# A hybrid Mamba, MLP and stream-mixing layer: bank, order, buffers and adds at the end of its second phase

## What was changed

- Block 15's streams are transposed into `b_up[0]` and copied to a free place in `up_raw`, so the two blocks of the last tile share neither bank nor copy; the planned times of both change.
- In all tiles the logits are read 0.8 us later in the planner's clock (last tile 1.6 us later). In the last tile the chain is planned 0.3 us and not 2.2 us after the exps, and the branch input (`x_pre`) goes into the list that is served behind the chains.
- Blocks 10 to 12: GpSimd issues each of the four adds as a DMA with accumulation, and VectorE waits for the last.
- Blocks 14 and 15: `mix` lies in `up_raw`; their shares are made 12 rounds before the chain ends; two of the four products get buffers in `up_raw`; the first-layer value x1 is restored in `xs` by ScalarE, and VectorE does the normalising and the last sum.
- Block 14's share is made by ScalarE (16 and not 20 VectorE steps).

```diff
-            BEAT, SHORT = 4.4, 2.95
+            BEAT, SHORT, ADD, LOGITS = 4.4, 2.95, 4.2, 1.4
+            def tr_of(b):
+                return tr[:, :] if b < NBLK - 1 else up_raw[:, 4, :]
+            def tr_bank(b):
+                return b_tr if b < NBLK - 1 else b_up[0]
+            LATE = (NBLK - 2, NBLK - 1)
+            def prod_of(b, n):
+                return up_raw[:, n, :] if b in LATE and n >= 2 else prod[:, (shared.index(b) * 4 + n) % 2, :]
+            def mix_of(b):
+                return up_raw[:, b - LATE[0], :] if b in LATE else mix[:, turn[b] % MX, :]
+            MOVED = range(10, 13)
...
-                        chains.append([due["logits", b] + 0.6, logits(m), (0.235, 0.1)])
+                        chains.append([due["logits", b] + (2.2 if m == NA - 1 else LOGITS), logits(m), (0.235, 0.1)])
...
-                        chains.append([due["exps", u] + 2.2, sinkhorn(u), (0.26, 0.145) if n == 4 else (0.235, 0.112)])
+                        chains.append([due["exps", u] + (0.3 if now[0] > LAST else 2.2), sinkhorn(u), (0.26, 0.145) if n == 4 else (0.235, 0.112)])
...
-                            front.append([now[0] + 0.3, x_pre(m), m])
+                            (wide if m == NA - 1 else front).append([now[0] + 0.3, x_pre(m), m])
...
                         for k in range(SINK):
+                            if u == len(UNITS) - 1 and k == SINK - 12:
+                                for b in LATE:
+                                    take_turn(b)
+                                    init_mix(b)
...
+                    def move_products(b):
...
+                        for n in range(4):
+                            k = i * 4 + n
+                            t = due["share", b] if n == 0 else due["product", b, n - 1]
+                            due["product", b, n] = scalar_slot(max(t + 1.3, adds.get(k - 2, 0) + 0.3, free[0]))
+                            free[0] = due["product", b, n] + 1.3
+                            due["add", b, n] = max(due["product", b, n] + 1.7, adds.get(k - 1, 0) + 0.1)
+                            adds[k] = due["add", b, n] + ADD
+                            while due["add", b, n] > now[0]:
+                                yield None
+                        while adds[k] > now[0]:
+                            yield None
+                        added(dve, k)
+                        yield from mix_stats(b)
...
                     def final(b):
+                        if b in LATE:
+                            dve.wait_ge(lnf, scale_steps(b) + 2)
+                            v.tensor_scalar(mix_of(b), mix_of(b), fm[:, b, 0:1], fr[:, b:b + 1],
+                                            ALU.subtract, ALU.mult).then_inc(fin_n, 1)
+                            yield 0.47
+                            dve.wait_ge(x1_back, LATE.index(b) + 1)
+                            dve.wait_ge(fin_n, mixed[b] + 1)
+                            v.tensor_tensor(mix_of(b), mix_of(b), xs[:, b % XS, :], ALU.add)\
+                                .then_inc(fin, 1)
...
+                    def add_product(b, n):
+                        k = shared.index(b) * 4 + n
+                        if n == 0:
+                            pool.wait_ge(ini_ready, inits.index(b) + 1)
+                        pool.wait_ge(prod_ready, k + 1)
+                        if k > 0:
+                            added(pool, k - 1)
+                        pool.dma_start(mix_of(b), prod[:, k % 2, :], accum_op=ALU.add)\
+                            .then_inc(mix_moved, 16)
...
+                    def x1_again(b):
+                        act.wait_ge(lnx, NA * 8)
...
+                        a.activation(xs[:, b % XS, :], xs[:, b % XS, :], ACT.Identity,
+                                     bias=xc[:, b:b + 1], scale=xri[:, b:b + 1]).then_inc(x1_back, 1)
```

More of the change, by code:

```diff
@@ L1386, in mamba_mlp_mhc @@
             mix_added = sem("mixing_products_added")
+            mix_moved = sem("mixing_products_added_by_dma")
             mx_step = sem("mixing_steps")
@@ L1404, in th_of, with scale_steps, added @@
                 return th_early[:, i, :] if i < EARLY else th[:, i % 2, :]
+            def tr_of(b):
[3 more added lines that the diff above has]
+            LATE = (NBLK - 2, NBLK - 1)
+            def scale_steps(b):
+                return mixed[b] * 4 if b not in LATE else (NBLK - 2) * 4 + (mixed[b] - NBLK + 2) * 2
+            def prod_of(b, n):
[3 more added lines that the diff above has]
+            MOVED = range(10, 13)
+            def added(eng, k):
+                if k // 4 in MOVED:
+                    eng.wait_ge(mix_moved, 16 * (k - 4 * MOVED.start + 1))
+                else:
+                    eng.wait_ge(mix_added, k + 1 - 4 * len([i for i in MOVED if i * 4 <= k]))
+            inits = []
             due = {}
@@ L1537, in streams @@
                                             ALU.subtract, ALU.mult).then_inc(xn_ready, 1)
[L1538 to L1541, removed]
+                            if m < NA - 1:
+                                at = bank_session(now[0] + 0.5, "transpose", b)
+                                due["transpose copy", b] = scalar_slot(max(at + 0.5, due.get(("logits", b - 1), 0) + 0.5))
+                                bank[0] = due["transpose copy", b] + 0.65
+                                due["logits", b] = tensor_slot(bank[0])
+                            else:
+                                if b < NBLK - 1:
+                                    bank_session(now[0] + 0.5, "transpose", b)
+                                else:
+                                    copies["transpose", b] = bank[1]
+                                    bank[1] += 1
+                                    due["transpose", b] = now[0] + 0.5
+                                due["transpose copy", b] = due["transpose", b] + 1.2
+                                due["logits", b] = due["transpose copy", b] + 0.7
+                                bank[0] = due["logits", b]
                             yield 0.485
-                        chains.append([due["logits", b] + 0.6, logits(m), (0.235, 0.1)])
+                        chains.append([due["logits", b] + (2.2 if m == NA - 1 else LOGITS), logits(m), (0.235, 0.1)])
                     def logits(m):
@@ L1594, in mixer_inputs, with init_mix, take_turn @@
                         due["exps", u] = scalar_slot(now[0] + 0.3)
-                        chains.append([due["exps", u] + 2.2, sinkhorn(u), (0.26, 0.145) if n == 4 else (0.235, 0.112)])
+                        chains.append([due["exps", u] + (0.3 if now[0] > LAST else 2.2), sinkhorn(u), (0.26, 0.145) if n == 4 else (0.235, 0.112)])
                         yield 0.2
+                    def init_mix(b):
+                        due["share", b] = scalar_slot(max(now[0] + 0.3, free[0]))
+                        inits.append(b)
+                        free[0] = due["share", b] + 1.3
+                    def take_turn(b):
+                        turn[b] = len(at_turn)
+                        at_turn.append(b)
                     def begin_mixing(u):
                         for b in [m * CA + t for m in UNITS[u][0] for t in range(CA)]:
-                            turn[b] = len(at_turn)
-                            at_turn.append(b)
+                            if b not in LATE:
+                                take_turn(b)
                             if b in OWN_BLOCKS:
@@ L1606, in begin_mixing @@
                                 shared.append(b)
-                                wide.append([now[0] + 0.3, add_products(b)])
+                                moved = shared.index(b) in MOVED
+                                wide.append([now[0] + 0.3, (move_products if moved else add_products)(b)])
                     def sinkhorn(u):
@@ L1638, in sinkhorn @@
                         for k in range(SINK):
+                            if u == len(UNITS) - 1 and k == SINK - 12:
+                                assert len(at_turn) == NBLK - 2
+                                for b in LATE:
+                                    take_turn(b)
+                                    init_mix(b)
                             if k > 0:
@@ L1675, in x_pre @@
                             if b in own:
-                                dve.wait_ge(mx_step, own[b] * 20 + 20)
+                                dve.wait_ge(mx_step, own[b] * 16 + 16)
                             elif b in shared:
-                                dve.wait_ge(ini_ready, shared.index(b) + 1)
+                                dve.wait_ge(ini_ready, inits.index(b) + 1)
                         for n4 in range(4):
@@ L1705, in mix_stats @@
                             dve.wait_ge(mom_f, mixed[b])
-                        v.bn_stats(f6[:, :], mix[:, turn[b] % MX, :]).then_inc(f_stats, 1)
+                        v.bn_stats(f6[:, :], mix_of(b)).then_inc(f_stats, 1)
                         yield 0.62
@@ L1711, in mix_stats @@
```

(117 more changed lines are left out.)

5 lines of the change are left out of this document (3 added, 2 removed).

## The program it belongs to

```python
x = x + layernorm(mamba2_and_mlp(layernorm(x)))   # x: (2, 1024, 512), float32
x = x + layernorm(mhc(layernorm(x)))

def mhc(x):                                       # x as 4 streams of 128 features
    x_norm = x * rsqrt(mean(x * x) + eps)
    H_res  = sinkhorn_log(x_norm @ W_res.T + H_res_base)       # 4x4 per token, 50 rounds, tau 0.1
    H_pre  = softmax(x_norm @ W_pre.T + H_pre_base)            # 4 per token
    H_post = softmax(x_norm @ W_post.T + H_post_base)          # 4 per token
    H_res  = (1 - g) * I + g * H_res                           # g = sigmoid(gate)
    y      = einsum('btnc,btn->btc', x_streams, H_pre) @ W_branch
    mixed  = einsum('btij,btjc->btic', H_res, x_streams)
    return mixed + einsum('btc,btn->btnc', y, H_post)
```

## The kernel as it stood

| | before |
|---|---|
| median of three runs, us | 973.07 |
| profiled execution: time / span, us | 976.02 / 974.3 |
| busy share PE / DVE / ACT / POOL | 81% / 83% / 44% / 14% |
| DVE busy, 840 to 854 us | 13.86 of 14 |
| DVE busy, 854 to 866 us | 7.63 of 12 |
| DVE busy, 866 to 900 us | 32.96 of 34 |
| DVE busy, 900 to 940 us | 37.01 of 40 |
| DVE busy, 940 us to the end | 23.02 of 34.3 |

### Profiler output for the unedited kernel

How to read it: one execution, slowest core, us unless ns; L and a number is a source line. 1 busy time by engine, 2 the same in 40 slices (tenths; PEclk the granted TensorE clock), 3 DMA queues, 4 the chain that set the end, 5 groups by cost and what they waited for, 6 DMA issues and landing times.

```text
span 974.3 us, 18051 instructions
## 1 busy us (share of the span) xinstructions
PE 793.4 (81%) x5408; PEld 708.7 (73%) x5408; DVE 804.7 (83%) x3851; ACT 432.0 (44%) x1116; POOL 134.9 (14%) x283
## 2 busy tenths in 40 slices
PE   4799999999987889999999999999999999520000
PEld 4688788788776877999998899898889998420000
DVE  6888898898775365489898898898898988989985
ACT  5445555565565443231316414615524624425232
POOL 2123213222121000101002001110110110201010
PEclk9899999999999999999999999999999999855555
DMA  9001011011132344523223223242241232000000
GB/s 336 33 23 66 6 61 65 22 43 43 43 140 99 135 132 144 180 56 109 55 65 100 93 61 98 66 120 76 66 131 55 76 110 55 34 1 22 0 22 22
DMA packets 34149, 74.57 MB, mean 77 GB/s; under 512 B 4112, under 2 KB 6800, under 8 KB 33552
## 3 DMA queue, kind: packets, MB, share of 16 engines
q1 hardware_dynamic: 34064, 73.58, 23.6%
HBM read 57.31 MB, written 16.25 MB: 76 GB/s over the span
## 4 chain that ended last, share of the span: by engine, by line
PE 28%; DVE 23%; ACT 5%; issue 4%; DMA 3%; POOL 1%; SPq 0%; DVEq 0%; ACTq 0%; POOLq 0%
PE bank L170 17%; PE bank L2128 8%; DVE colv L1651 3%; DVE colv L1654 3%; DVE pm L1657 3%; DVE pm L1647 2%; DVE rowv L1644 2%; DVE rowv L1641 2%; ACT prod L2046 2%; DMA down_lo_scr<-dn_lo 2%; PE bank L2147 2%; DMA dn_raw<-in_down_w 1%; DVE th L1467 1%; DVE g_lo L1475 1%; DVE mix L1765 1%
## 5 line engine op out<-in xcount | busy, mean ns | idle before, releaser
L170 PE MATMUL bank<-h_hi,up_hi 128*128 128x256 f32 x448 | 128.5, 287 | 4.1 <-DVE up_lo L1435 4.1
L170 PE MATMUL bank<-h_hi,gate_hi 128*128 128x256 f32 x448 | 127.9, 285 | 0.7 <-PEq L308 0.7
L170 PE MATMUL bank<-h_lo,up_hi 128*128 128x256 f32 x448 | 126.6, 283 | 0.0
L170 PE MATMUL bank<-h_hi,up_lo 128*128 128x256 f32 x448 | 126.6, 283 | 0.0
L170 PE MATMUL bank<-h_hi,gate_lo 128*128 128x256 f32 x448 | 125.7, 281 | 0.0
L170 PE MATMUL bank<-h_lo,gate_hi 128*128 128x256 f32 x448 | 125.1, 279 | 0.0
L1999 ACT CAST g_hi<-th 128x256 fp32r<-128x256 f32 x100 | 40.5, 405 | 142.0 <-DVE th L1467 137.2
L1079 PE MATMUL bank<-u_hi,win_hi 128*128 128x256 f32 x320 | 99.0, 310 | 3.2 <-DVE u_lo L758 1.4
L1992 ACT ACTIVATE th<-bank 128x256 f32<-128x256 f32 x100 | 38.5, 385 | 135.6 <-PE bank L170 135.4
L2128 PE MATMUL bank<-dn_hi,g_hi 128*128 128x512 f32 x224 | 90.6, 404 | 2.6 <-DVE g_lo L1475 2.5
L1079 PE MATMUL bank<-u_lo,win_hi 128*128 128x256 f32 x320 | 91.6, 286 | 0.0
(11 more groups left out here) (221 smaller groups left out, 2117.8 us busy)
## 6 DMA issues: line engine op xcount, KB each, us to landing
dn_lo<-down_lo_scr SPq DMA_DIRECT2D x98, 256.0 KB, 2.6
x_t<-in_x SPq DMA_DIRECT2D x8, 512.0 KB, 4.8
h_scr<-h SPq DMA_DIRECT2D x8, 512.0 KB, 2.6
h2t_scr<-h2t SPq DMA_DIRECT2D x8, 512.0 KB, 2.9
h_first<-h2t_scr SPq DMA_DIRECT2D x8, 512.0 KB, 4.0
hm<-h_scr SPq DMA_DIRECT2D x8, 512.0 KB, 4.3
xs<-in_x SPq DMA_DIRECT2D x8, 512.0 KB, 4.7
out<-mix SPq DMA_DIRECT2D x16, 256.0 KB, 2.6
```

The costliest lines, as they stand in the source:

```text
L170: ins = t_.matmul(out, wv[:, j, k * P:k * P + P], hv[:, m % 2, k, :], start=(n == 0), stop=(n == 3 * KD - 1))
```

## On the chip

The edit saved 1.7% of the run time.

The changed kernel takes 956.37 us, the median of four runs (954.78 to 959.0), against 973.14 before: 16.8 us less, a ratio of 0.9825 with a 95% interval of 0.9801 to 0.9849. The prediction said 958.

What follows compares the result with a forecast made beforehand. VectorE and the last tile's chain were taken to set the end. Start 3.2, adds 7.3 and tail 6.5 us sum to 17, less 2 for late DMA adds: 958 us expected, 8 times in 10 between 950 and 968.

Steps and rivals of the forecast that it cites:

- What bounds the end: After the last matmuls, at about 842 us, VectorE, the last tile's 50 normalising rounds and mixing of blocks 14 and 15.
- The chain's start: Last tile's chain: logits 1.6 us earlier, first step about 4 us after their reading, not 7.7; 5.2 earlier, net 3.2.
- the eight operations of the branch input: Now between the last chain's steps, they take back about 2 us of its earlier start.
- VectorE's idle time at the logits: At the last tile's logits, VectorE's 4.37 us of idle time gets other chains' steps.
- The adds: In the last chain's run, twelve of 16 move to DMA queues: eight save 5.4 us, four about 1.9, together 7.3.
- the tail: From 954.03 us to the end, behind the last chain: about 14 us instead of 20.3, so 6.5 less.
- run on ScalarE under block 14's mixing: Behind the last chain, block 15's four products no longer wait for buffers and overlap that 4.28 us mixing.
- GpSimd's scale for block 15: Behind the last chain, two scales and not four on GpSimd, 1.0 us in the tail's list.
- The 2 us set aside for DMA adds that land late: Taken off the sum because VectorE waits in order for each block's last DMA add.
- The slower ending: DMA adds take about 6.5 us, not 4.2; three blocks stall VectorE some 28 us, time near 984; slower: 0.05.

## Afterwards

### Why the prediction was right

The main cause of the 16.8 us is VectorE's time during the last normalising chain: twelve adds of 128x512 that moved to the DMA queues. With these adds alone put back on VectorE the kernel took 966.08 us instead of 956.37, and the chain 90.2 us instead of 81.1. The rest are three smaller parts, each put back alone: blocks 14 and 15 behind the chain 4.0 us, the own bank 1.9, the order of the last chain 1.8 (by traces, from the last tile's first stream write to the end; the medians moved by 3.6, 2.0 and 3.0). The four add up to about 17 us by traces, with 9.2 for the adds, against 16.2 between the two kernels, so they act nearly independently of each other.

- What bounds the end (VectorE and the last chain): right. From the last tile's first stream write to the end the kernel before took 123.5 us and the changed one 107.3. The last MLP matmul of the kernel before ended at 839.8 us, not at about 842, and its last small ones at 869.7, not 868.6; nothing in the sum hangs on either.
- The chain's start, forecast 5.2 us earlier, came 5.9 earlier: 1.85 at the logits, 4.03 between their reading and the first step. That the eight operations of the branch input, now between the chain's steps, would take about 2 us of it back was right; with the old order alone put back the chain started 4.06 us later and ran 2.30 shorter.
- The prediction also named VectorE's idle time at the logits as filled. It was (4.37 to 0.96 us), and the sum rightly gave nothing for it: with the read alone planned early again VectorE idled 1.6 us more, and the end did not move. Two other chains lost that time, and the last chain, which ends last, did not.
- The adds, forecast 7.3 us (eight at 0.68, four at about 0.5), brought 8.6 in the old order of the last chain and 9.1 in the new. The two prices were nearly right: with the adds back on VectorE each add widened the gap between two steps by about 0.6 us beside two chains and by about 0.5 beside one, 6.8 us for the twelve. What the forecast put at nothing are VectorE's waits for ScalarE's operations around the adds: with them it stood idle 2.0 us longer in the last chain's run.
- The step that missed is the tail, all that follows the last mixers: 6.5 us were forecast and 4.0 came, since the prediction let block 15's four products "run on ScalarE under block 14's mixing". They did not. The planner fixed them only after that mixing, behind the restoring of block 14's x1, which itself waits for the mixing; they started 5.4 us after the mixers, and VectorE then waited 0.7 us for them and 0.93 for block 14's scale. The sum also left out that block 14's last two operations (1.2 us) stand between block 15's adds. With the products alone put ahead in ScalarE's queue the tail fell from 16.6 to 15.0 us, so 1.6 of the 2.5 missed came back. About 0.5 of the rest is GpSimd's scale for block 15, forecast at 1.0 us: it took 1.55 there, 1.07 of it the power operation that took 0.54 in the changed kernel. And the forecast's own list for the tail adds up to 13.7 us, which it rounded to 14, and 14 from 20.3 is 6.3 and not 6.5.
- The 2 us set aside for DMA adds that land late were not needed: with two exceptions (4.7 and 5.4 us) they followed each other every 3.8 to 4.1 us where 4.2 were planned, and VectorE waited for none. The slower ending that the prediction named, adds of 6.5 us each and a time near 984, did not occur. The Trainium skill, "DMA: Bandwidth & Descriptors", section "Anatomy of one DMA — SWDGE (gpsimd) path", gives a fit of 2.0 us plus bytes over 436e3 for a DMA that GpSimd issues, from which an estimate for 256 KB is 2.6 us. Here the accumulating one took 3.3 us from issue to landing, and the measurement decides.

So 958 was close to 956.37 partly by luck, because misses cancelled: the tail was over-counted by 2.5 us and the branch input's cost taken 0.3 too small, the start and the adds were under-counted by 0.7 and about 1.3, and 2 us were taken off for nothing.

What stays open: the tail's 4.0 us were measured as one piece, and what the earlier shares, the buffers and the shorter scaling each bring is not shown. In the changed kernel the last tile's MLP took 64.3 us from output to output where the kernel before took 65.5, and so it did in kernels that keep the later reading of the other tiles' logits. These 1.2 us lie ahead of the parts summed above. Whether that reading is the cause was not tried alone.

### What to carry to other kernels

When one engine runs several chains of dependent steps, an operation put between them costs most of its time while the chains together fill the engine (0.6 of 0.68 us here) and less once one chain is left (0.5 of 0.68); add the waits that it brings into a queue served in order (2.0 us for twelve adds here). A price read from two stretches of different kernels holds only if both hold the same other work; the gap between two steps is the safer reading. Idle time of an engine counts only if the chain that ends last loses it. Where queues execute in a planned order, look for an instruction that needs nothing but stands behind one that waits: the buffers for early products were there, and the queue order kept them unused.

### What the runs showed of the hardware

A DMA with accumulation from one 256 KB buffer into another took GpSimd 0.86 us to issue (0.85 to 1.07, twelve of them) and landed 3.3 us after its issue (3.2 to 3.8, up to 4.1 in the kernel with block 15's products first). From 871.2 to 904.0 us, while seven of them ran, VectorE was busy 32.67 of 32.80 us.

GpSimd's one-column power operation took 0.54 us when VectorE was idle and 1.07 to 1.08 us when VectorE was adding, in the same place of the program. GpSimd's timelines of block 14's and 15's scale, in the changed kernel and then with block 15's products first:

```profile
943.39 0.54 POOL L2047 TENSOR_TENSOR fr<-fv,halfc 128x1 f32<-128x1 f32 x1
...
949.70 0.54 POOL L2047 TENSOR_TENSOR fr<-fv,halfc 128x1 f32<-128x1 f32 x1
```

```profile
944.28 1.08 POOL L2048 TENSOR_TENSOR fr<-fv,halfc 128x1 f32<-128x1 f32 x1
...
948.05 1.07 POOL L2048 TENSOR_TENSOR fr<-fv,halfc 128x1 f32<-128x1 f32 x1
```

At 944.28 VectorE was in its adds of 128x512, at 948.05 in block 14's last sum of the same size; at 943.39 and 949.70 in the other kernel it waited. The Trainium skill, "SBUF — State Buffer", section "Who interferes with whom", says that a VectorE instruction with two SBUF inputs contends with a GpSimd instruction that reads SBUF. The rows fit that; no run here takes the contention apart.
